# Side work of the masked softmax on one PSUM bank, the other bank for maxima and probabilities

## The diff under test

The side work of batch 1 (`plan_spline`) takes all of its turns on bank 7 instead of on banks 6 and 7, and so does the side work of batch 0 within the softmax (`plan_masked(0)`). Bank 6 goes to the maxima of groups 1 and 2, which then have three banks, and to the scores of groups 4 and 5 (counted from 0), so that groups 2 to 7 all have three banks of scores. The order of the instructions in each engine's program is unchanged.

```diff
--- before.py
+++ after.py
@@ -462,12 +462,12 @@
             u_ln["b", b], u_features[b] = turns(MAIN_T, 4), turns(MAIN_S, GROUPS * SPANS + 2)
             plan_context(b, "b")
 
-        def plan_spline(b):
-            u_ctx_out["b", b], u_ln["c", b], u_gates[b], u_onehot[b] = turns(SIDE, 4), turns(SIDE, 4), turns(SIDE, 8), turns(SIDE, 10)
-            u_ln["d", b], u_qk[b], u_v[b] = turns(SIDE, 4), turns(SIDE, 8), turns(SIDE, 4)
-
-        def plan_masked(b):
-            u_out["d", b], u_ln["e", b], u_keys[b] = turns(SIDE, 8), turns(SIDE, 4), turns(SIDE, 7)
+        def plan_spline(b, banks):
+            u_ctx_out["b", b], u_ln["c", b], u_gates[b], u_onehot[b] = turns(banks, 4), turns(banks, 4), turns(banks, 8), turns(banks, 10)
+            u_ln["d", b], u_qk[b], u_v[b] = turns(banks, 4), turns(banks, 8), turns(banks, 4)
+
+        def plan_masked(b, banks):
+            u_out["d", b], u_ln["e", b], u_keys[b] = turns(banks, 8), turns(banks, 4), turns(banks, 7)
 
         def plan_route(b, banks):
             u_ctx_out["e", b], u_ln["f", b], u_route[b] = turns(banks, 4), turns(banks, 4), turns(banks, 2)
@@ -476,8 +476,8 @@
         plan_after_heads(0)
         plan_heads(1)
         plan_after_heads(1)
-        plan_spline(0)
-        plan_spline(1)
+        plan_spline(0, SIDE)
+        plan_spline(1, SIDE[1:])
         GROUP_ORDER = [(b, g) for b in range(BATCH) for g in range(GROUPS)]
         MAX_BLOCKS = [(j, t, half) for j in range(HPG) for t in range(TILES) for half in range(t // TPS + 1)]
         KEY_BLOCKS = [(c, kb) for c in range(SPANS) for kb in range((c + 1) * TPS)]
@@ -499,8 +499,8 @@
             if 0 <= count < len(GROUP_ORDER) * len(KEY_BLOCKS):
                 n, (c, kb) = count // len(KEY_BLOCKS), KEY_BLOCKS[count % len(KEY_BLOCKS)]
                 return (n, c) if kb == (c + 1) * TPS - 1 else None
-        max_banks = {1: MAIN_T, 2: MAIN_T, 3: MAIN_T + SIDE[1:], 4: MAIN_T + SIDE[1:], 5: MAIN_T, 6: MAIN_T, 7: MAIN_T + SIDE[1:]}
-        score_banks = {0: MAIN_S, 1: MAIN_S, 2: MAIN_S + SIDE[:1], 3: MAIN_S + SIDE[:1], 4: MAIN_S, 5: MAIN_S, 6: MAIN_S + SIDE[:1], 7: MAIN_S + SIDE[:1]}
+        max_banks = {1: MAIN_T + SIDE[:1], 2: MAIN_T + SIDE[:1], 3: MAIN_T + SIDE[1:], 4: MAIN_T + SIDE[1:], 5: MAIN_T, 6: MAIN_T, 7: MAIN_T + SIDE[1:]}
+        score_banks = {0: MAIN_S, 1: MAIN_S, 2: MAIN_S + SIDE[:1], 3: MAIN_S + SIDE[:1], 4: MAIN_S + SIDE[:1], 5: MAIN_S + SIDE[:1], 6: MAIN_S + SIDE[:1], 7: MAIN_S + SIDE[:1]}
 
         def plan_groups(groups):
 
@@ -513,9 +513,9 @@
 
         u_heads["d"] = {(*key, c): turns((4 + c,), 2, (1,)) for key in GROUP_ORDER for c in range(SPANS)}
         plan_groups((1, 2, 3, 4))
-        plan_masked(0)
+        plan_masked(0, SIDE[1:])
         plan_groups((5, 6, 7, 8))
-        plan_masked(1)
+        plan_masked(1, SIDE)
         plan_context(0, "e")
         plan_context(1, "e")
         plan_route(0, SIDE)
```

## What the kernel has to compute

```python
# layer 0
x = x + linear_attention(_layernorm(x))
x = x + context_attention(ctx, _layernorm(x))
x = x + spline_layer(_layernorm(x))          # side work, per token
# layer 1, causal softmax attention
qkv = _layernorm(x) @ w_attn + b_attn        # side work
scores = jnp.einsum('bhqd,bhkd->bhqk', q, k) / jnp.sqrt(jnp.float32(HD))
scores = jnp.where(causal[None, None, :, :], scores, neg)
attn = jax.nn.softmax(scores, axis=-1)
ctx = jnp.einsum('bhqk,bhkd->bhqd', attn, v)
x = x + ctx @ w_proj + b_proj                # side work
x = x + masked_context_attention(_layernorm(x), ctx_1024)
x = x + routed_experts(_layernorm(x))
```

## The kernel as it stood

| | before |
|---|---|
| time, median of 3 runs | 1286.78 us |
| the profiled execution | 1288.49 us, span 1287.2 us |
| TensorE busy | 1080.6 us (84%) |
| VectorE busy | 812.3 us (63%) |
| ScalarE busy | 579.1 us (45%) |
| GpSimd busy | 399.7 us (31%) |
| maxima of the softmax (VectorE) | 384, first at 465.7 us, last at 844.4 us, 195.9 us busy |
| score blocks of the maxima (TensorE) | 288, 99.2 us busy, 34.7 us idle before them |

### Profiler output for the unedited kernel

The page is one execution under the profiler, slowest core; times in us unless marked ns, Lnnn a source line. Parts: engine busy times, 40 slices in busy tenths (PEclk is TensorE's granted clock), DMA queues, the critical chain, the costliest instruction groups (busy, mean ns, idle before and its releaser), DMA issues.

```text
span 1287.2 us, 19441 instructions
## 1 busy us (share of the span) xinstructions
PE 1080.6 (84%) x6344; PEld 655.5 (51%) x6344; DVE 812.3 (63%) x2238; ACT 579.1 (45%) x1185; POOL 399.7 (31%) x463
## 2 busy tenths in 40 slices
PE   4688977997768886789999998999996888989994
PEld 2244644574434463234444454435555457877873
DVE  4767646668466548676577676726766964733476
ACT  2333025742267613256766644675452542434431
POOL 3231023320166412016200010002421740677772
PEclk9999988998679987598999999999996998998997
DMA  6155748572000180303233312006000220554665
GB/s 193 65 107 115 99 62 267 167 120 33 1 0 23 65 148 0 50 1 59 90 51 51 51 21 30 2 2 187 23 1 1 89 72 19 160 183 148 199 198 201
DMA packets 63201, 107.90 MB, mean 84 GB/s; under 512 B 13433, under 2 KB 35291, under 8 KB 62816
## 3 DMA queue, kind: packets, MB, share of 16 engines
q1 hardware_dynamic: 55104, 76.61, 26.7%
q0 software_dynamic: 7680, 17.07, 3.6%
q10 hardware_dynamic: 320, 12.98, 3.1%
HBM read 74.75 MB, written 48.89 MB: 96 GB/s over the span
## 4 chain that ended last, share of the span: by engine, by line
PE 53%; DVE 24%; ACT 8%; issue 7%; DMA 3%; POOL 2%; SPq 1%; ACTq 0%; DVEq 0%; POOLq 0%
PE psum L1054 7%; PE psum L933 5%; PE psum L719 5%; PE psum L903 4%; DVE mx L1809 4%; PE psum L955 4%; PE psum L1073 3%; PE psum L831 3%; PE psum L806 3%; PE psum L817 2%; PE psum L619 2%; DVE small L1584 2%; DVE work L1597 2%; PE psum L1040 1%; DVE X L1994 1%
## 5 line engine op out<-in xcount | busy, mean ns | idle before, releaser
L1809 DVE TENSOR_REDUCE mx<-psum 128x1 f32<-128x512 f32 (+3 forms) x384 | 195.9, 551 | 90.2 <-PE psum L903 46.5
L903 PE MATMUL psum<-stack_area 96*128 96x512 bf16 (+3 forms) x288 | 99.2, 354 | 34.7 <-DVE mx L1809 26.7
L1321 ACT ACTIVATE work<-psum 128x512 f32<-128x512 f32 (+1 forms) x192 | 92.4, 527 | 58.8 <-PE psum L958 37.6
L806 PE MATMUL psum<-area 128*128 128x308 f32 x256 | 101.7, 485 | 16.5 <-DVE work L1597 8.6
L2108 POOL TENSOR_TENSOR work<-work,small 128x308 f32<-128x308 f32 x108 | 75.7, 707 | 115.4 <-DVE small L1600 115.3
L2019 POOL TENSOR_SCALAR rstd<-mv 128x4 f32<-128x4 f32 (+1 forms) x26 | 6.1, 236 | 335.2 <-DVE mv L1418 278.3
L1321 ACT ACTIVATE HT<-psum 128x384 f32<-128x384 f32 (+2 forms) x192 | 80.9, 465 | 51.2 <-PE psum L958 33.9
L955 PE MATMUL psum<-stack_area 98*128 98x512 bf16 (+3 forms) x288 | 95.0, 342 | 8.3 <-ACT work L1321 3.5
L1054 PE MATMUL psum<-area,work 128*128 x384 | 94.5, 391 | 5.8 <-ACT work L1353 5.8
L817 PE MATMUL psum<-const_tile,work 128*77 128x128 f32 x512 | 81.3, 285 | 15.3 <-ACT stack_area L1233 8.1
L817 PEld LDWEIGHTS psum<-const_tile,work 128*77 128x77 f32 x512 | 63.3, 153 | 52.9 <-POOL work L2108 31.7
(11 more groups left out here) (270 smaller groups left out, 2461.2 us busy)
## 6 DMA issues: line engine op xcount, KB each, us to landing
rows_by_slot<-in_unused_rows ACTq DMA_DIRECT2D x2, 6336.0 KB, 32.2
W<-rows_by_slot SPq DMA_DIRECT2D x48, 264.0 KB, 2.9
stack_area<-parts_a0q SPq DMA_DIRECT2D x24, 128.0 KB, 4.5
stack_area<-parts_a0k SPq DMA_DIRECT2D x24, 128.0 KB, 7.0
stack_area<-parts_a1q SPq DMA_DIRECT2D x24, 128.0 KB, 4.8
stack_area<-parts_a1k SPq DMA_DIRECT2D x24, 128.0 KB, 7.0
H<-outs_by_token SPq DMA_DIRECT2D x6, 512.0 KB, 4.1
area<-outs_by_token SPq DMA_DIRECT2D x6, 512.0 KB, 5.8
```

Of the source, the lines that this page charges most:

```text
L806: done = pe.matmul(s, queries[:, g // 2 if masked else g, t * P:(t + 1) * P], keys[:, g, :, :].rearrange("p j k -> p (j k)"), start=True, ...
L903: done = pe.matmul(u.bank(k)[:, 0:cols], stack["q"][0:KSTACK, j, t * P:(t + 1) * P], stack["k"][0:KSTACK, j, half * SPAN:half * SPAN + col ...
L1321: act.activation(p[:, 0:cols], u.bank(k)[:, 0:cols], ACT.Exp).then_inc(*u.empties(k))
L1809: dve.tensor_reduce(mxt[n % 2][:, j, t, half:half + 1], u.bank(k)[:, 0:cols], AX.X, ALU.max).then_inc(*u.empties(k))
```

## Forecast, written ahead of the run

TensorE was taken to be near its own bound, so that only its waits could be won. Gain 13 us less loss 8 us gave 5 us: 1286.8 − 5, about 1282 us, with a range of 1271 to 1292 us.

## Measured

Change in run time: +1.1%.

The changed kernel takes 1299.07 us (median of 10 runs, 1296.72 to 1305.78) against 1285.28 us before (median of 10 runs too, 1279.88 to 1289.87): a ratio of 1.0114, 95% interval 1.0093 to 1.0135, so 13.8 us slower. Its profiled execution took 1302.68 us, with a span of 1301.4 us. All engines run the same instructions in the same order as before, so that the n-th instruction of an engine can be set beside the n-th of before.

A forecast was written before the change was run, and what follows sets the result against it.

The forecast's parts named there:

- what the third banks give: Groups 1 and 2 (maxima) and 4 and 5 (third bank of probabilities, as the prediction words it): a gain of 13 us.
- what one side bank costs: Side work: each product waits for the eviction of the one before, a loss of 8 us.
- The third bank of maxima would remove about 9 us of waits: Groups 1 and 2: TensorE's matmul waits for emptied banks of maxima fall by about 9 us; weight-load waits are not added.
- the clock 3 us more: Granted clock, 0.75 from 522 to 580 us: a denser TensorE may get some back, say 3 us.
- The third bank of scores would give about 1 us: Groups 4 and 5: about 1 us gained, since TensorE hardly waits for an exponential there.
- The four value products were put at 3 us: Value products drained at the end of the side work: some 1 us exposed each, 3 us lost.
- Transposes and keys of batch 0 were put at 2 us together: Transposes and the keys of batch 0, with one side bank: another 2 us lost.
- The table products were put at 3 us: Eight table products in neighbouring steps, each seeing two copies of 0.21 and 0.38 us: about 0.4 us each, 3 us lost.
- Queries and keys would not feel it: Queries and keys in the side work: they come three steps apart and should not feel the single bank.
- The strongest way to the other side: Groups 1 and 2: evictions queued behind ScalarE's exponentials hold TensorE 0.6 us for some 25 products, 15 us; slower by over 1%: 0.09.

## Review

### Why the prediction was wrong

The forecast was 1282 us, in a range of 1271 to 1292; measured were 1299.07 us against 1285.28 before, a ratio of 1.0114 (1.0093 to 1.0135).

The main cause: a side product is a product of TensorE for the work beside the softmax. With one PSUM bank for them, a side product can't start until VectorE or ScalarE has emptied the one before. TensorE works in program order, so it stands there with all its score blocks behind it. This costs where side products follow each other closely. Set beside the trace of before, the 384 row maxima of the softmax (8 groups of 48, counted from 0) fall behind by 14.1 us in three places: 5.9 us at the context projections, transposes and gates in group 0, 4.6 us at the four value products at the end of group 2, and 3.6 us at the keys and values of batch 0 in group 6. With side products on two banks again in these three places, the third bank of scores given up in groups 4 and 5, and the third bank left to most maxima of groups 1 and 2, the kernel took 1285.54 us, as before the change (ratio 1.0012, 0.9991 to 1.0032).

The Trainium skill, PSUM — Partial Sum Buffer, section "Engine vs sequencer instructions", says that matmuls start and complete in program order and that the queues of ScalarE and VectorE are strict FIFO. The traces agree: while the second value product waited 1.61 us for the first to be emptied, no block of maxima or scores was started, and the order of every engine's instructions was the same before and after.

Two steps of the prediction failed, by about as much each: what the third banks give (13 us forecast, 4.4 us by the medians of the kernels with and without them) and what one side bank costs (8 us forecast, 18.8 us). Point by point:

- **The third bank of maxima would remove about 9 us of waits, and the clock 3 us more.** This failed, and it is the largest single term. TensorE's waits for maxima in groups 1 and 2 went from 11.7 to 9.7 us, and to 12.0 us in a kernel with one side bank and no third bank. But 1.8 us came back as one wait of a table product, which only the kernels with the third bank have. In all, from maximum 40 to 136 TensorE stood 23.3 us with the bank and 22.6 us without it. By how far the maxima fall behind (2.8 us without the bank, 0.8 us with it) the bank is worth 2.0 us, which is no more than the scatter: two kernels with equal banks here differ by 2.2 us. The 9 us came from setting groups 1 and 2, with side work, beside the groups after them, with three banks and no side work. What differed was not only the bank: in groups 1 and 2 VectorE also runs the spline and gate chain. The longest wait, 3.5 us, fell only to 3.1 us with the third bank: a bank more defers a wait for an absent VectorE by one block, it doesn't bring VectorE back. The trace of before had a sign of this. In group 0 the maxima have four banks (0 to 3, as no other scores are made yet), and beside VectorE's side work TensorE still waited 13.9 us for them from 466 to 522 us (`PE psum L903 <- DVE mx L1809: 13.9, 13, 2.7`). The clock gave nothing that can be seen: cut at the same two maxima, 40 and 136, it was 0.79 before and 0.80 after.
- **The third bank of scores would give about 1 us.** Right: 1.4 and 1.5 us in the two kernels that have it, 0.0 us in the three variants that don't.
- **One bank for the side work would cost 8 us.** The mechanism held, the size did not: one side bank without third banks took 1303.43 us, 18.8 us over the kernel before (ratio 1.0133, 1.0097 to 1.0169). The four value products were put at 3 us and cost 4.6. Transposes and keys of batch 0 were put at 2 us together; the keys and values alone cost 3.6, since the emptying of a keys product is eight instructions, 2.22 us. The table products were put at 3 us and cost nothing of that kind: with one side bank and no third bank none of their matmuls waited. Left out was group 0: its context projections, transposes and gates, 16 products that run before bank 6 is of use to anyone, cost 5.9 us. With them alone on two banks again the kernel took 1292.57 us.
- **Queries and keys would not feel it.** Not quite: from 529 to 652 us they waited 1.6 us for ScalarE in three waits, where the kernel before has none. The spacing in steps was not what decided, as the table products, in neighbouring steps, did not wait for it.
- **The strongest way to the other side, about 25 products at 0.6 us each, 1297 us.** Near in its sum by luck, and wrong in its place: it put the loss behind ScalarE's exponentials in groups 1 and 2, where the maxima fell behind by only 0.8 us up to the value products. At the value products and at the keys it was VectorE that was waited for, in group 0 both engines.

So instead of 13 − 8 = 5 us gained, the sum is 4.4 gained − 18.8 lost = 14.4 us lost, by the medians beside the kernel with one side bank and no third banks; the change itself measured 13.8 us. Of the 4.4 us the traces show 1.4 us as the third bank of scores; the rest is not told apart from scatter.

### What to carry to other kernels

Before a bank is taken from a rotation, list the stretches in which its products follow each other with nothing between, drains at the end of a stage above all, and price each at matmul plus emptying instead of the larger of the two (the value products: 2.85 us each instead of 1.83). Products spaced by other work were nearly free to hold on one bank here. A wait measured beside side work can't be priced by a stretch that has the extra bank and no side work: two things differ, and here the bank was worth some 2 us of the 9, if that. A wait that gets shorter is not yet time won: look whether the engine waits for the same work a few instructions later. A bank can also be lent by the turn, as the kernel that matched the old time did for the value products, rather than for a whole stage.

### What the runs showed of the hardware

The same matmuls cost more time where the granted clock is low, and this blurs a comparison of single traces. Windows from maximum 320 to 328, around the keys and values of batch 0: the kernel before, the one with the masked half undone (the same banks here), the changed one, and the one with one side bank and no third bank:

```profile
792.70:805.80 13.10, 10.43 (x55) 4.44 (x55) 9.47 (x30) 4.71 (x9) 0.00 (x0) 0.87 0.00 0
...
800.50:814.70 14.20, 11.81 (x55) 5.01 (x55) 9.53 (x30) 4.74 (x9) 0.00 (x0) 0.76 0.00 0
...
803.50:820.20 16.70, 11.12 (x55) 4.61 (x54) 9.60 (x29) 4.55 (x9) 0.00 (x0) 0.80 0.00 0
...
808.90:826.50 17.60, 12.26 (x55) 5.36 (x54) 9.62 (x29) 4.68 (x9) 0.00 (x0) 0.71 0.00 0
```

Of the 3.6 us lost in the changed kernel, some 2.9 are standing (5.6 us instead of 2.7) and 0.7 are longer matmuls. The last side product of batch 0, four matmuls of 128x256, took 1.09 us before and 1.99 us after. It is tempting to say that the longer standing (2.34 and 2.32 us instead of 1.89) brought the clock down. The kernel with the masked half undone speaks against it: with one wait of 1.89 us, as before, its product took 1.99 us too. The window around it, and a window of the kernel before right behind its own product:

```profile
803.88 1.99 PE L993 MATMUL psum<-W,ctx_t 128*77 128x256 f32 x4 [1.89 <-DVE area L1849]
```

```profile
803.50:806.50 3.00, 2.62 (x9) 1.18 (x13) 2.89 (x12) 0.16 (x1) 0.00 (x0) 0.50 0.00 0
```

```profile
797.20:800.60 3.40, 3.40 (x15) 1.22 (x15) 1.34 (x6) 0.60 (x1) 0.00 (x0) 0.50 0.00 0
```

So the granted clock fell from the 2.4 GHz level to the 1.2 GHz level behind this standing in the kernel before as well (0.99 from 795.5 to 797.2 us, then 0.50), only after its product had run. Whether one bank made the low stretch longer isn't shown.

The same scatter shows between two kernels with the same banks in group 0. From 495 to 499 us the clock was 1.00 in the changed kernel and 0.50 in the one without third banks, whose first three gate products took 1.22 to 1.25 us instead of 0.70 to 0.73; its lag in group 0 was 8.1 us, that of the changed kernel 5.9. Why the clock was back in one and not in the other isn't shown. A lag in a stretch with such changes of clock is then uncertain by some 2 us, and the end of the kernel, behind the softmax, gave or took up to 3 us between profiled executions (the kernel without third banks had a lag of 20.7 us at the last maximum and of 17.8 us in its span).
